# A quarter of the sort columns scattered as single words by POOL instead of multiplied on TensorE

## The edit

POOL takes the first 78 columns: VectorE multiplies their source and destination codes to one word an edge and computes the cell's index, and POOL issues 78 indirect transfers of 128 words each into a zeroed DRAM table of 128 x 392 cells. SyncE loads that table when all 78 have landed, and VectorE adds it to TensorE's bank before it takes the codes out. The other 235 columns are sorted as before; 10 instead of 8 follow each tile from the 64th on, and ScalarE's share of the step one-hots, per batch beside the tiles, is 2, 1 instead of 2, 2, 1. Some semaphores are merged.

```diff
-    ACT_COLS = (2, 2, 1)
+    ACT_COLS = (2, 1)
...
-    COLUMNS_PER_TILE = 8
+    COLUMNS_PER_TILE = 10
+    SCATTERED = 78
+    SORTED = EC - SCATTERED
...
+    cell_table = nc.dram_tensor("cell_table", [P * STEPS, 1], F32).ap()
...
+            sp.wait_ge(cells_put, 16 * SCATTERED)
+            sp.dma_start(cells, cell_table.rearrange("(p s) a -> p (s a)", p=P)).then_inc(cells_in, 16)
...
+            pool.dma_start(cell_table.rearrange("(p s) a -> p (s a)", p=P), zrow[:, 0:STEPS]).then_inc(y_zeroed, 16)
+            pool.wait_ge(put_ready, 2)
+            pool.wait_ge(y_zeroed, 16 * 2)
+            for j in range(SCATTERED):
+                g.indirect_dma_start(cell_table, bass.IndirectOffsetOnAxis(ap=tmp_i[:, j:j + 1], axis=0),
+                                     src_f[:, j:j + 1], None).then_inc(cells_put, 16)
...
+            first = slice(0, SCATTERED)
+            v.tensor_tensor(src_f[:, first], src_f[:, first], dst_w[:, first], ALU.mult).then_inc(put_ready, 1)
+            v.scalar_tensor_tensor(tmp_i[:, first], row_f[:, first], float(STEPS), step_f[:, first], ALU.mult, ALU.add
+                                   ).then_inc(put_ready, 1)
...
-            for batch in range((EC + COLS - 1) // COLS):
+            for batch in range((SORTED + COLS - 1) // COLS):
                 at_least(dve, oh_used, (batch - 1) * COLS)
-                columns = range(batch * COLS, min((batch + 1) * COLS, EC))
+                columns = range(SCATTERED + batch * COLS, min(SCATTERED + (batch + 1) * COLS, EC))
...
-            dve.wait_ge(oh_used, EC)
-            cells = bank[5][:, 0:STEPS].bitcast(I32)
-            v.tensor_scalar(mantissa, cells, 13, SRC_SIGN - 1, ALU.arith_shift_right, ALU.bitwise_and)
+            dve.wait_ge(oh_used, SORTED)
+            dve.wait_ge(cells_in, 16)
+            link(v.tensor_tensor(cells, cells, bank[5][:, 0:STEPS], ALU.add))
+            cell_bits = cells.bitcast(I32)
+            v.tensor_scalar(mantissa, cell_bits, 13, SRC_SIGN - 1, ALU.arith_shift_right, ALU.bitwise_and)
```

More of the change, by code:

```diff
@@ L86, in gnn_moe_kernel @@
     X_GROUPS = [range(n, min(n + X_STAGE, XT_TILES)) for n in range(EARLY_END, XT_TILES, X_STAGE)]
-    assert XT_TILES % 2 == 1 and STEPS % GRP == 0 and STEPS <= 512 and N <= 2 * SRC_SIGN and ETAIL > 0 and EC % SORT == 1 and NB <= P
+    assert XT_TILES % 2 == 1 and STEPS % GRP == 0 and STEPS <= 512 and N <= 2 * SRC_SIGN and ETAIL > 0 and SCATTERED <= EJ and NB <= P
     h_table = nc.dram_tensor("h_table", [R * NPAD, 2 * D], F16).ap()
+    cell_table = nc.dram_tensor("cell_table", [P * STEPS, 1], F32).ap()
     xn_rows = nc.dram_tensor("xn_rows", [NPAD, D], F32).ap()
@@ L161, in gnn_moe_kernel @@
         ONE_HOTS = ROWS + SORT * STEPS + 2 * STEPS
-        work = sb("work", [P, max(ONE_HOTS // 2 + 4 * EC, RING * D + GRP * P // 2 + 168)])
+        work = sb("work", [P, max(ONE_HOTS // 2 + 4 * EC + STEPS, RING * D + GRP * P // 2 + 168)])
         half = work[:, 0:ONE_HOTS // 2].bitcast(F16)
@@ L176, in gnn_moe_kernel @@
         mantissa = work[:, D:D + STEPS].bitcast(I32)
+        cells = work[:, ONE_HOTS // 2 + 4 * EC:ONE_HOTS // 2 + 4 * EC + STEPS]
         logit_t = work[0:NX, 0:NPAD]
@@ L309, in gnn_moe_kernel @@
         slots_set = sem("slots_set")
-        split_turn = sem("split_turn")
         oh_ready = sem("oh_ready")
         oh_used = sem("oh_used")
+        put_ready = sem("put_ready")
+        cells_put = sem("cells_put")
+        cells_in = sem("cells_in")
         bt_ready = sem("bt_ready")
@@ L319, in gnn_moe_kernel @@
         gidx_ready = sem("gidx_ready")
-        gather_turn = sem("gather_turn")
+        pool_turn = sem("pool_turn")
         tiles_in = sem("tiles_in")
@@ L388, in gnn_moe_kernel @@
         pair_ready = sem("pair_ready")
-        low_turn = sem("low_turn")
         at = [tiles_at]
@@ L425, in act_cols @@
         def act_cols(batch):
-            return min(ACT_COLS[batch % 3] if batch < H_BATCHES else max(ACT_COLS), EC - batch * COLS)
+            return min(ACT_COLS[batch % len(ACT_COLS)] if batch < H_BATCHES else max(ACT_COLS), SORTED - batch * COLS)
         def act_cols_before(batch):
@@ L642, in _ @@
                     pool.wait_ge(agg_done, last)
-                    pool.sem_inc(gather_turn, 1)
+                    pool.sem_inc(pool_turn, 1)
                 slot = (t + 1) % RING
@@ L653, in split @@
                     pool.wait_ge(w_in[b], 16 * (i + 1))
-                    pool.sem_inc(split_turn, 1)
+                    pool.sem_inc(pool_turn, 1)
                     if e == 1:
@@ L666, in _ @@
             pool.sem_inc(y_stored[1], 16)
-            pool.wait_ge(y_zeroed, 16)
+            pool.wait_ge(y_zeroed, 16 * 2)
             pool.wait_ge(xn_stored, 16 * NT)
@@ L714, in _ @@
                 pool.wait_ge(y_stored[b], until[b])
-                pool.sem_inc(low_turn, 1)
+                pool.sem_inc(pool_turn, 1)
             bring_back(0)
@@ L774, in step_functions @@
                     act.wait_ge(steps_set, 1)
-                    act.wait_ge(y_zeroed, 16)
+                    act.wait_ge(y_zeroed, 16 * 2)
                 at_least(act, oh_used, (batch - 1) * COLS)
@@ L779, in step_functions @@
                 for c in cs:
-                    j = batch * COLS + c
+                    j = SCATTERED + batch * COLS + c
                     s.activation(step_dist[:, c, :], iota_h[:], ACT.Square, bias=nstep_f[:, j:j + 1]).then_inc(step_dist_ready, 1)
                 for c in cs:
-                    j = batch * COLS + c
+                    j = SCATTERED + batch * COLS + c
                     act.wait_ge(step_dist_ready, act_cols_before(batch) + c + 1)
-                    s.activation(oh_step[:, j % SORT, :], step_dist[:, c, :], ACT.Relu, scale=ndst_w[:, j:j + 1], bias=dst_w[:, j:j + 1]
+                    s.activation(oh_step[:, (j - SCATTERED) % SORT, :], step_dist[:, c, :], ACT.Relu, scale=ndst_w[:, j:j + 1], bias=dst_w[:, j:j + 1]
                                  ).then_inc(step_hot_ready, 1)
@@ L801, in _ @@
                     count_less(2 * n + 1, 2 * n + 2)
-                while batches * COLS < columns_after(n).stop and batches * COLS < EC:
+                while batches * COLS < columns_after(n).stop and batches * COLS < SORTED:
                     step_functions(batches)
@@ L814, in _ @@
             copy_rest(HT - 1)
-            while batches * COLS < EC:
+            while batches * COLS < SORTED:
                 step_functions(batches)
@@ L996, in sort_column @@
                     pe.wait_ge(step_hot_ready, act_cols_before(batch) + act_cols(batch))
-                mm(bank[5][:, 0:STEPS], row_src[:, j % SORT, :], oh_step[:, j % SORT, :], start=(j == 0), stop=(j == EC - 1),
+                mm(bank[5][:, 0:STEPS], row_src[:, j % SORT, :], oh_step[:, j % SORT, :], start=(j == 0), stop=(j == SORTED - 1),
                    skip_group_check=True).then_inc(oh_used, 1)
@@ L1030, in _ @@
             h_rest(HT - 1)
-            for j in range(columns_after(HT - 1).stop, EC):
+            for j in range(columns_after(HT - 1).stop, SORTED):
                 sort_column(j)
@@ L1452, in _ @@
             link(v.tensor_tensor(tile_col[:], tile_col[:], tilecol[:], ALU.add))
-            dve.wait_ge(y_zeroed, 16)
+            dve.wait_ge(y_zeroed, 16 * 2)
             for m in range(4):
@@ L1458, in _ @@
             next_type(R - 1)
-            for batch in range((EC + COLS - 1) // COLS):
+            for batch in range((SORTED + COLS - 1) // COLS):
                 at_least(dve, oh_used, (batch - 1) * COLS)
-                columns = range(batch * COLS, min((batch + 1) * COLS, EC))
+                columns = range(SCATTERED + batch * COLS, min(SCATTERED + (batch + 1) * COLS, EC))
                 for j in columns[act_cols(batch):]:
-                    v.tensor_scalar(oh_step[:, j % SORT, :], iota_h[:], step_f[:, j:j + 1], dst_w[:, j:j + 1], ALU.is_equal, ALU.mult)
+                    v.tensor_scalar(oh_step[:, (j - SCATTERED) % SORT, :], iota_h[:], step_f[:, j:j + 1], dst_w[:, j:j + 1], ALU.is_equal, ALU.mult)
@@ L1466, in _ @@
                 for j in columns:
-                    last = v.tensor_scalar(row_src[:, j % SORT, :], iota_h[:, 0:P], row_f[:, j:j + 1], src_f[:, j:j + 1],
+                    last = v.tensor_scalar(row_src[:, (j - SCATTERED) % SORT, :], iota_h[:, 0:P], row_f[:, j:j + 1], src_f[:, j:j + 1],
                                            ALU.is_equal, ALU.mult)
                 last.then_inc(oh_ready, 1)
-            dve.wait_ge(oh_used, EC)
-            cells = bank[5][:, 0:STEPS].bitcast(I32)
-            v.tensor_scalar(mantissa, cells, 13, SRC_SIGN - 1, ALU.arith_shift_right, ALU.bitwise_and)
@@ L1475, in _ @@
-            v.tensor_scalar(src_sums, bank[5][:, 0:STEPS], 0.0, float(SRC_SIGN), ALU.is_lt, ALU.mult)
-            link(v.scalar_tensor_tensor(row_of_step[:], bank[5][:, 0:STEPS], 0.0, type_row, ALU.not_equal, ALU.mult))
+            dve.wait_ge(oh_used, SORTED)
```

(5 more changed lines are left out.)

## The computation

```python
out = jnp.einsum('ni,oi->no', x, W_self)
h_rel = jnp.einsum('ni,roi->rno', x, W_rel)
msg = h_rel[edge_type, src]
seg = edge_type * N + dst
agg = jax.ops.segment_sum(msg, seg, num_segments=R * N).reshape(R, N, d_out)
cnt = jnp.maximum(jax.ops.segment_sum(ones, seg, num_segments=R * N).reshape(R, N, 1), 1.0)
out = out + jnp.sum(agg / cnt, axis=0) + bias
...
x = x + gnn(layernorm(x), src, dst, edge_type) + mix(layernorm(x))
x = x + experts(layernorm(x))   # the best 2 of 8 for each row
```

## Baseline

| | |
|---|---|
| median of 3 runs (lowest to highest) | 1246.36 us (1244.71 to 1247.51) |
| the profiled execution: its time, its span | 1245.91 us, 1243.8 us |
| busy share of the span: TensorE, VectorE, ScalarE, POOL | 84%, 51%, 51%, 43% |
| granted TensorE clock, mean | 0.940 |
| last columns of the sort on TensorE begin | 380.10 us |

### One profiled run, no edit

The page is one execution under the profiler, slowest core; times in us unless marked ns, Lnnn a source line. Parts: engine busy times, 40 slices in busy tenths (PEclk is TensorE's granted clock), DMA queues, the critical chain, the costliest instruction groups (busy, mean ns, idle before and its releaser), DMA issues.

```text
span 1243.8 us, 19422 instructions
## 1 busy us (share of the span) xinstructions
PE 1049.5 (84%) x4747; PEld 686.5 (55%) x4748; DVE 632.3 (51%) x1744; ACT 629.5 (51%) x1396; POOL 533.7 (43%) x440
## 2 busy tenths in 40 slices
PE   5989999998656877899999888763999958999992
PEld 4767777665222333344444333322888846888881
DVE  6889999878994111122334455665333312333335
ACT  4925555888996656688777998520111101111110
POOL 2000000000002777777766776402875588478113
PEclk9989999999786998999999999976999988999996
DMA  7373332112302777777796776437653592344225
GB/s 242 131 274 112 119 123 90 68 61 97 132 1 69 211 212 209 211 212 211 212 329 191 210 196 192 128 110 264 236 204 110 204 377 84 118 148 181 77 74 173
DMA packets 79914, 205.26 MB, mean 165 GB/s; under 512 B 10399, under 2 KB 10783, under 8 KB 79829
## 3 DMA queue, kind: packets, MB, share of 16 engines
q0 software_dynamic: 31264, 103.71, 28.1%
q1 hardware_dynamic: 40532, 85.85, 19.2%
q10 hardware_dynamic: 8032, 14.68, 3.3%
HBM read 157.34 MB, written 46.86 MB: 164 GB/s over the span
## 4 chain that ended last, share of the span: by engine, by line
PE 59%; DVE 10%; DMA 9%; ACT 7%; issue 7%; POOL 4%; POOLq 2%; DVEq 0%; SPq 0%; ACTq 0%
PE pair L952 7%; PE pair L954 7%; PE pair L953 7%; PE bank L952 6%; PE bank L954 6%; PE bank L953 6%; DMA work<-h_table,gidx 5%; PE pair L1079 5%; DVE work L1467 4%; PE pair L1080 3%; DVE work L1465 3%; ACT work L828 3%; ACT dist L826 2%; PE bank L1236 2%; POOLq L641 2%
## 5 line engine op out<-in xcount | busy, mean ns | idle before, releaser
L645 POOL DMA_INDIRECT work<-h_table,gidx x313 | 296.2, 946 | 445.8 <-DVE gidx L1487 335.5
L1079 PE MATMUL pair<-work 128*128 x392 | 153.7, 392 | 57.1 <-SPq L525 23.8
L931 ACT ACTIVATE hT_hi<-bank 128x512 fp32r<-128x512 f32 x54 | 32.4, 600 | 274.7 <-PE bank L1236 274.7
L828 ACT ACTIVATE work<-dist,ones 128x128 f16<-128x128 f32 x392 | 157.4, 402 | 12.7
L826 ACT ACTIVATE dist<-iota_f,ndst 128x128 f32<-128x128 f32 x392 | 152.4, 389 | 15.8 <-PE pair L1043 10.3
L1080 PE MATMUL pair<-work 128*128 x392 | 152.1, 388 | 0.0
L1506 DVE TENSOR_SCALAR count_f<-pair,w_scale 128x1 f32<-128x1 f32 x80 | 17.4, 218 | 261.7 <-PE pair L1081 261.3
L663 POOL TENSOR_TENSOR weights<-w_raw,weights 128x4096 fp32r<-128x4096 f32 x14 | 126.2, 9014 | 1.2
L1079 PEld LDWEIGHTS pair<-work 128*128 128x128 f16 x392 | 38.3, 98 | 156.0 <-issue 144.0
L952 PE MATMUL pair<-weights,xT_hi 128*128 x216 | 88.6, 410 | 17.5 <-POOL weights L663 15.8
L997 PE MATMUL bank<-work 128*128 128x392 bf16 x313 | 71.3, 371 | 35.2 <-DVE work L1467 28.9
(11 more groups left out here) (292 smaller groups left out, 2137.0 us busy)
## 6 DMA issues: line engine op xcount, KB each, us to landing
w_raw<-in_w SPq DMA_DIRECT2D x16, 2048.0 KB, 11.3
h_table<-stage SPq DMA_DIRECT2D x80, 256.0 KB, 2.0
wrel_raw<-in_w_rel_t SPq DMA_DIRECT2D x7, 1024.0 KB, 11.0
y_slots<-work POOLq DMA_DIRECT2D x1, 6912.0 KB, 27.5
y_slots<-y_sb ACTq DMA_DIRECT2D x27, 256.0 KB, 2.0
xs<-x_slots ACTq DMA_DIRECT2D x25, 256.0 KB, 5.0
work<-h_table,gidx POOLq DMA_INDIRECT x313, 3.7
b_row<-in_b SPq DMA_DIRECT2D x8, 512.0 KB, 4.6
```

The lines of the kernel that those rows point to most:

```text
L645: g.indirect_dma_start(msg[:, slot, :], None, h_table, bass.IndirectOffsetOnAxis(ap=gidx[:, t:t + 1], axis=0)).then_inc(gathered[slot], 16)
L828: s.activation(oh_dst[:, t % GRP, :], dist[:, t % 2, :], ACT.Relu, scale=-1.0, bias=ones[:, 0:1]).then_inc(ohd_ready, 1)
L1079: mm(agg[:, one, :], hot, msg[:, bass.ds(slot, 1), 0:D], start=False, stop=False, skip_group_check=True)
```

## Measured

Run time went down by 2.3%.

The changed kernel takes 1218.84 us (median of 4 runs, 1215.6 to 1221.53) where the kernel before took 1246.93 us beside it: a ratio of 0.9769, 95% interval 0.9744 to 0.9794, or 28 us less. The profiled execution took 1215.6 us over a span of 1213.7 us.

A forecast was written before the change was run, and what follows sets the result against it. TensorE was taken to bound the tiles and VectorE the tail. The terms -46 (tail) + 10 (tiles) + 1 (cells) + 10 (POOL beside VectorE) gave -25 us: 1221 us, 8 in 10 between 1204 and 1254.

The forecast's parts named there:

- The tail: After the last relation tile: 75 instead of 185 columns remain, 18.3 batches fewer at 2.51 us, a gain of 46 us.
- The tiles: Last 16 relation tiles: 10 columns where 8 were, three evenly loaded engines hardly overlapping well, 81 us, a loss of 10.
- POOL beside VectorE: POOL and VectorE getting in each other's way: an allowance of 10 us more.
- Adding the cells: Adding the scattered table's cells to the sort's sums: a cost of about 1 us.
- The sum: Whole kernel: the gain and the three costs together give 25 us less.
- The scatters' time: POOL's 78 scatters at 0.946 us take 74 us; started before 235.65 us they end by 310, ahead of the tail's end.
- The strongest rival: POOL writes descriptors only while VectorE rests; 56 of 74 us left after 347, kernel about 1270 us; chance a fifth.

## Looking back

### Why the prediction held in its sum, and where its terms did not

**Main cause.** The kernel became 28 us faster because VectorE, which sets the pace of the sort after the last relation tile at 2.51 us for a batch of six columns, has 78 columns (13 batches) less to write, and POOL, idle until then, takes them over at a cost to the tiles of 0.7 us in the old order of columns and 2.4 us in the new one. With the scatters alone, in the old order of 8 columns a tile, the kernel took 1215.96 us against 1244.90 us before (ratio 0.9765); the whole change gives 0.9769. With the new order alone, 10 columns a tile and no scatters, it took 1248.44 us (ratio 1.0035). So the gain is the scatters', and the new order is worth nothing with this buffer of 12 columns.

**The tail: right.** The forecast was 46 us less, by 18.3 batches of 2.51 us. The time from the last tile's end (SyncE's first load after it) to VectorE's first instruction on the sorted cells went from 76.1 us (305.69 to 381.82) to 30.7 us (321.14 to 351.86): 45.4 us less. Of the 18.3 batches 5.3 are only work moved into the tiles, which have to pay for it.

**The tiles: the loss was mis-sized, 16 us for 10, and its reason was missed.** The prediction took 10 us for the order of ten columns a tile, because three engines loaded almost evenly would overlap badly. With the order alone, without scatters, the stretch from the sort's first columns to the last tile's end grew from 72.4 to 88.5 us: 16.1 us. The engines were not too heavily loaded: they waited for each other, VectorE 14.1 us for TensorE to free columns and TensorE 11.5 us for VectorE's columns, between 235 and 304 us of the changed kernel. The buffer holds two batches of six, and a batch may be written only when the one two before it is used up. Ten columns a tile and six a batch meet again only after three tiles. In between, the columns that free a batch come too late for VectorE to write it, or two of them, during the next tile's products: TensorE found ten columns ready after one tile, six after the next and eight after the third, and waited for the rest. With a buffer of 16 columns instead of 12 and the engines' work unchanged, the same stretch took 74.0 us, where the changed kernel needed 90.9, and the kernel took 0.9637 of the time before, against 0.9769. The step that failed is this term: it took the busy times, 72 us at most, and a guess for poor overlap up to 81 us, and how far the buffer lets VectorE run ahead stood nowhere in it.

A small part of the loss is TensorE's clock. From 230 to 240 us of the changed kernel TensorE was busy only 7.2 of 10 us; from 240.0 to 243.4 us the granted clock was then 0.50, the 1.2 GHz level, and a product on the chain took 0.43 us instead of 0.23, about 1.6 us in all. With the larger buffer the clock stayed at 1.00 in the tiles.

**POOL beside VectorE: the allowance of 10 us was several times too large.** With the 78 scatters taken out and all else kept, the kernel took 1216.82 us (ratio 0.9766, the changed kernel 0.9769), and the stretch from the first columns to the last tile's end took 88.5 us instead of 90.9: 2.4 us. In the order with 8 columns a tile it took 73.1 us with the scatters and 72.4 before. Adding the cells, forecast at 1 us, made the way from VectorE's first instruction on the cells to TensorE's next product 0.2 us longer (2.76 to 2.97 us).

**The sum: near, in part by luck.** The forecast was 25 us less, and the measured 28. The order cost 6 us more than its term and POOL some 8 us less than its allowance. That these two errors nearly cancelled was not foreseen.

**The scatters' time: mis-sized, without effect.** The prediction counted 74 us, 78 times 0.946. The trace has 0.962 us and a gap of 0.3 us between two, so about 100 us: they began early, at 217.4 us, and still the last started at 316.9 us, where the forecast had them end by 310. The same gap stood between the gathers of the kernel before and was left out of the sum. The table was in SBUF at 329.1 us, 22.8 us before VectorE added it.

**The strongest rival did not happen.** It had POOL write descriptors only while VectorE rests, and a kernel of 1270 us. VectorE was busy 69.5 of 86 us in the tiles, and POOL went on at 0.962 us a scatter. With the larger buffer VectorE rested only 2 of 73 us there, and POOL still issued 58 scatters in 55.6 us of its time. One scatter shows what the fear was about. The timeline of the changed kernel (start us, duration us, engine, line, operation, output and input):

```profile
222.74 0.97 POOL L646 DMA_INDIRECT cell_table<-src_f,tmp_i  x1 [0.30 <-issue]
223.21 2.29 DVE L1342 TENSOR_TENSOR wrel_lo<-wrel_raw,wrel_hi 128x2048 fp32r<-128x2048 f32 x1
224.02 2.32 POOL L646 DMA_INDIRECT cell_table<-src_f,tmp_i  x1 [0.30 <-issue]
...
226.64 0.96 POOL L646 DMA_INDIRECT cell_table<-src_f,tmp_i  x1 [0.30 <-issue]
```

The scatter that started inside VectorE's 2.29 us instruction with two SBUF inputs took 2.32 us, and ended 0.84 us after that instruction (223.21 + 2.29 = 225.50; 224.02 + 2.32 = 226.34). The run with 8 columns a tile and the run with the larger buffer have the same single long scatter, 2.32 us, beside the same instruction. The Trainium skill, "SBUF — State Buffer", section "Who interferes with whom", says that such an instruction with two SBUF inputs contends with a GpSimd instruction that reads SBUF, and that the port pair they share is an exclusive lock. This long scatter, whose indices lie in SBUF, agrees. The other direction does not show: the scatter before it ran until 223.71 us, and VectorE's instruction, begun at 223.21, took 2.29 us as it did in the kernel before, where POOL was idle:

```profile
225.85 2.29 DVE L1328 TENSOR_TENSOR wrel_lo<-wrel_raw,wrel_hi 128x2048 fp32r<-128x2048 f32 x1
```

The sort's one-hots last 0.3 to 0.4 us each; beside them the median scatter took 0.962 us, where a gather took 0.946, so no wait of any length shows there.

### What to carry to other kernels

When one engine sets the pace of a stage and another is idle in it, even a slow way of doing the same work pays, if it begins early and ends before the stage does: here 100 us of POOL bought 29 us (1244.90 to 1215.96, in the old order). When work is moved into a stage whose engines feed each other, count beside the busy times how many pieces the buffer lets the writer run ahead, in the unit in which the reader takes them; here mutual waits between the same two engines in one window were the sign that the buffer bound and not the work. Test the two halves of a change apart: one of them may carry all of the gain.

### What the runs showed of the hardware that was not expected

POOL's instruction for an indirect transfer took nearly the same time for very different rows: 0.962 us for a scatter of 128 words of four bytes and 0.946 us for a gather of 128 rows of 2 KB, with 0.3 us between two in both. VectorE pays a little for POOL's company: its step one-hots took 393 ns in the mean beside the scatters (235 to 304 us), and 377 ns with the scatters taken out; its row one-hots 336 ns, and 308 without. That is about 4.9 us over the 90 and 119 instructions of that stretch. Part of it stayed hidden behind the waits: from the sort's first columns to the last tile's end the two runs differ by 2.4 us.
